# The sums of a relational graph layer: half of the gathered tiles multiplied as two rounded parts with a 0/1 matrix, and a gather ring of 48 places

### Which function is being tuned?

```python
def _rel_graph_conv(h, src, dst, etypes, norm, basis, comp, bias, loop_w, apply_relu):
    n = h.shape[0]                              # 1024 nodes, 512 features, 17408 edges
    hb = jnp.einsum('nd,bdo->bno', h, basis)    # 4 bases
    coef = comp[etypes]                         # 8 relations
    m = coef[:, 0, None] * hb[0][src]
    for b in range(1, basis.shape[0]):
        m = m + coef[:, b, None] * hb[b][src]
    m = m * norm[:, None]                       # one weight for each edge
    agg = jax.ops.segment_sum(m, dst, num_segments=n)
    out = agg + bias + h @ loop_w
    if apply_relu:
        out = jax.nn.relu(out)
    return out
...
h = _rel_graph_conv(emb, src, dst, etypes, edge_norm, basis0, comp0, bias0, loop0, True)
h = _rel_graph_conv(h, src, dst, etypes, edge_norm, basis1, comp1, bias1, loop1, False)
```

### What was edited?

Of each pair, the first tile is summed as before. For the second tile ACT scales the gathered rows by the edges' weights and rounds them to fp32r (`high`), DVE makes the 0/1 matrix without the weights and computes `weight * row - high` (`low`, also fp32r), and PE multiplies the 0/1 matrix with `high` and with `low`, in one pass each. ACT begins with this when the whole table is written. The parts lie in the room where the table was staged, which held eight of the ring's 32 pair places; the ring now has 24 pairs (48 tiles). DVE's loop is unrolled, and makes the matrices of one pair ahead of its `low` part.

```diff
@@ -1615,9 +1615,9 @@
     basis, loop_w, comp, bias = v.basis, v.loop_w, v.comp, v.rel_bias
     HOTS = 16
     EARLY = 24
-    RING = EARLY + 8
-    HOT_STEPS = TILES // HOTS
-    assert 0 < TILES - HOT_STEPS * HOTS and EARLY % 4 == 0 and PAIRS <= v.WORD * v.WORDS
+    RING = EARLY
+    SPLITS = HOTS // 2
+    assert EARLY % 4 == 0 and PAIRS <= v.WORD * v.WORDS
     SHARED = BINS // 2
     POOL_RELS = 2
     POOL_TERMS = POOL_RELS * (BASES - 1)
@@ -1642,27 +1642,27 @@
     more_room = v.weights[:].rearrange("p b k n -> p (b k) n")
     terms = rows_room[:, 0:2 * POOL_TERMS, :].rearrange("p (b r k) d -> p b r k d", b=2, r=POOL_RELS)
 
-    late_room = v.by_dst[:].rearrange("p a n -> p (a n)").rearrange("p (g d) -> p g d", d=D)
-    places = ([rows_room[:, n, :] for n in range(16)] + [more_room[:, n, :] for n in range(8)] + [x[:, n, :] for n in range(BINS)]
-              + [more_room[:, n, :] for n in range(8, 16)] + [h[:, n, :] for n in range(BINS)])
-    X_PLACE = 24
-    X_FREE = 2 * RING + X_PLACE + BINS
-    assert X_FREE <= TILES <= 4 * RING + X_PLACE
-    assert len(places) == 2 * EARLY
-    places += [late_room[:, n, :] for n in range(2 * (RING - EARLY))]
+    places = ([rows_room[:, n, :] for n in range(16)] + [x[:, n, :] for n in range(BINS)]
+              + [more_room[:, n, :] for n in range(16)] + [h[:, n, :] for n in range(BINS)])
+    X_PLACE = 16
+    X_FREE = 4 * RING + X_PLACE + BINS
+    assert X_FREE <= TILES <= 6 * RING + X_PLACE and len(places) == 2 * RING
+    split_room = v.by_dst_exact[:].rearrange("p a n -> p (a n)").rearrange("p (g d) -> p g d", d=D)
+    high = [split_room[:, 2 * n, :] for n in range(SPLITS)]
+    low = [split_room[:, 2 * n + 1, :] for n in range(SPLITS)]
 
     def gathered(pair, q):
         return places[2 * (pair % RING) + q]
     table = v.rel_table
     table_rows = table.rearrange("(r t p) d -> t p r d", r=RELS, p=P)
-    old_weights = [v.w4[:, k * P:(k + 1) * P] for k in range(KT)] + [v.wo[:, k // 2, k % 2, :] for k in range(4)] + [v.up[:, k, :] for k in range(2)]
-    hot = [sb(f"hot{r}", [P, P])[:] for r in range(HOTS - len(old_weights))] + old_weights
+    hot = [sb(f"hot{r}", [P, P])[:] for r in range(SPLITS - 2)] + [v.up[:, k, :] for k in range(2)]
+    hot_exact = [v.w4_exact[:, k * P:(k + 1) * P] for k in range(KT)] + [v.wo_exact[:, k // 2, k % 2, :] for k in range(SPLITS - KT)]
     rows_in = [sem(f"rows_in{r}") for r in range(RING)]
     table_out = [sem(f"table_out{b}") for b in range(2)]
     (turned, kept, based, act_term, dve_mix, pool_mix, hot_set, tile_summed,
-     row_step, out_done, bias_added, table_seen, x_back) = (sem(n) for n in (
+     row_step, out_done, bias_added, table_seen, x_back, high_set, low_set) = (sem(n) for n in (
          "turned", "kept", "based", "act_term", "dve_mix", "pool_mix",
-         "hot_set", "tile_summed", "row_step", "out_done", "bias_added", "table_seen", "x_back"))
+         "hot_set", "tile_summed", "row_step", "out_done", "bias_added", "table_seen", "x_back", "high_set", "low_set"))
     blk = c.enter_context(nc.Block())
 
     @blk.sync
@@ -1753,18 +1753,22 @@
                         k = rel * BASES + b
                         dve.scalar_tensor_tensor(row, ps[:, 4 * (t % 2) + b, :], comp[:, layer, k:k + 1], row, ALU.mult, ALU.add).then_inc(dve_mix, 1)
 
-        def one_hots(i, tiles):
-            for r in range(tiles):
-
-                dve.wait_ge(tile_summed, i * HOTS + r + 1)
-                t = bass.ds(i * HOTS + r, 1)
-                dve.tensor_scalar(hot[r], v.iota1[:], v.list_hot[:, t, 0:1].rearrange("p a b -> p (a b)"),
-                                  v.list_hot[:, t, 1:2].rearrange("p a b -> p (a b)"), ALU.is_equal, ALU.mult).then_inc(hot_set, 1)
-
-        one_hots(0, HOTS)
-        with dve.Fori(1, HOT_STEPS) as i:
-            one_hots(i, HOTS)
-        one_hots(HOT_STEPS, TILES - HOT_STEPS * HOTS)
+        def one_hots(pair):
+            n, slot = 2 * pair, pair % SPLITS
+
+            dve.wait_ge(tile_summed, n + 1)
+            dve.tensor_scalar(hot[slot], v.iota1[:], v.list_hot[:, n, 0:1], v.list_hot[:, n, 1:2], ALU.is_equal, ALU.mult).then_inc(hot_set, 1)
+            dve.wait_ge(tile_summed, n + 2)
+            dve.tensor_scalar(hot_exact[slot], v.iota1[:], v.list_hot[:, n + 1, 0:1], None, ALU.is_equal).then_inc(hot_set, 1)
+
+        one_hots(0)
+        for pair in range(PAIRS):
+            if pair + 1 < PAIRS:
+                one_hots(pair + 1)
+            n, slot = 2 * pair + 1, pair % SPLITS
+            dve.wait_ge(high_set, pair + 1)
+            dve.scalar_tensor_tensor(low[slot], gathered(pair, 1), v.list_hot[:, n, 1:2], high[slot].bitcast(F32),
+                                     ALU.mult, ALU.subtract).then_inc(low_set, 1)
         if layer == 1:
             dve.wait_ge(x_back, 16 * BINS)
             for t in range(BINS):
@@ -1799,6 +1803,14 @@
                         k = rel * BASES + b
                         act.activation(terms[:, t % 2, rel - RELS + POOL_RELS, b - 1, :], ps[:, 4 * (t % 2) + b, :], ACT.Copy,
                                        scale=comp[:, layer, k:k + 1]).then_inc(act_term, 1)
+
+        for b in range(2):
+            act.wait_ge(table_out[b], 32 * BINS // 2)
+        for pair in range(PAIRS):
+            n, slot = 2 * pair + 1, pair % SPLITS
+            act.wait_ge(rows_in[pair % RING], 32 * (pair // RING) + 32)
+            act.wait_ge(tile_summed, n + 1)
+            act.activation(high[slot], gathered(pair, 1), ACT.Copy, scale=v.list_hot[:, n, 1:2]).then_inc(high_set, 1)
         if layer == 0:
             for t in range(BINS):
                 act.wait_ge(bias_added, t + 1)
@@ -1861,11 +1873,14 @@
             pe.reg_alu(word, word, 3, ALU.logical_shift_right)
             at = pe.snap(bin_reg, min_val=0, max_val=BINS - 1)
             pe.wait_ge(rows_in[pair % RING], 32 * (pair // RING) + 32)
-            for q in range(2):
-                n = 2 * pair + q
-                pe.wait_ge(hot_set, n + 1)
-                pe.matmul(ps[:, bass.ds(at, 1), :], hot[n % HOTS], gathered(pair, q),
-                          start=False, stop=False, skip_group_check=True).then_inc(tile_summed, 1)
+            n, slot = 2 * pair, pair % SPLITS
+            out_ = ps[:, bass.ds(at, 1), :]
+            pe.wait_ge(hot_set, n + 1)
+            pe.matmul(out_, hot[slot], gathered(pair, 0), start=False, stop=False, skip_group_check=True).then_inc(tile_summed, 1)
+            pe.wait_ge(hot_set, n + 2)
+            pe.wait_ge(low_set, pair + 1)
+            pe.matmul(out_, hot_exact[slot], high[slot], start=False, stop=False, skip_group_check=True)
+            pe.matmul(out_, hot_exact[slot], low[slot], start=False, stop=False, skip_group_check=True).then_inc(tile_summed, 1)
             if EARLY <= pair < EARLY + (KT - 1) * HALF:
                 n = pair - EARLY
                 own_row(HALF + n // (KT - 1), [1 + n % (KT - 1)])
```

### What does the profiler show before the change?

The page is one execution under the profiler, slowest core; times in us unless marked ns, Lnnn a source line. Parts: engine busy times, 40 slices in busy tenths (PEclk is TensorE's granted clock), DMA queues, the critical chain, the costliest instruction groups (busy, mean ns, idle before and its releaser), DMA issues. The chain is left out here.

```text
span 1524.5 us, 19896 instructions
## 1 busy us (share of the span) xinstructions
PE 1406.5 (92%) x5533; PEld 787.4 (52%) x5540; DVE 1037.5 (68%) x2020; ACT 610.4 (40%) x1506; POOL 829.7 (54%) x1004
## 2 busy tenths in 40 slices
PE   5897789979999999998889899899999989999997
PEld 3674225656666666667346456344344444444443
DVE  8767997538888988887555732599833438994344
ACT  2346875346777777774510111453000036310000
POOL 3877760338777777771000024346777715576774
PEclk9999999989999999999989999899999989999999
DMA  7000000035444444447600030238987723797786
GB/s 275 25 26 28 27 26 18 7 100 133 119 126 123 126 125 121 127 117 140 248 0 0 0 139 28 90 137 313 353 279 211 208 64 115 249 343 225 210 264 179
DMA packets 141181, 207.58 MB, mean 136 GB/s; under 512 B 72768, under 2 KB 74304, under 8 KB 141120
## 3 DMA queue, kind: packets, MB, share of 16 engines
q0 software_dynamic: 40352, 123.02, 27.2%
q1 hardware_dynamic: 100448, 83.73, 17.4%
q10 hardware_dynamic: 320, 0.07, 0.0%
HBM read 147.83 MB, written 58.93 MB: 136 GB/s over the span
## 5 line engine op out<-in xcount | busy, mean ns | idle before, releaser
L1754 DVE SCALAR_TENSOR_TENSOR counts_by_dst<-ps,comp,counts_by_dst 128x512 f32<-128x512 f32 x336 | 222.3, 744 | 32.8 <-ACT counts_by_src L1800 31.2
L1841 PE MATMUL ps<-basis,h_cols 128*128 128x512 f32 x512 | 224.0, 601 | 1.5 <-PEq L1297 1.5
L1194 ACT ACTIVATE hot_y<-hot,slot 128x128 f32<-128x128 f32 x600 | 182.6, 388 | 0.1
L1091 POOL DMA_INDIRECT h_cols<-up_table,nodes x150 | 145.4, 970 | 43.5 <-issue 21.6
L1256 PEld LDWEIGHTS ps<-hot_y,msg 128*128 128x128 f32 x1200 | 157.7, 197 | 21.2 <-issue 1.4
L1841 PEld LDWEIGHTS ps<-basis,h_cols 128*128 128x128 f32 x512 | 98.7, 193 | 125.1 <-issue 120.4
L1256 PE MATMUL ps<-hot_y,msg 128*128 128x128 f32 x1200 | 160.2, 277 | 0.0
L1142 DVE TENSOR_TENSOR counts_by_dst<-counts_by_dst,ps 128x1024 f32 x76 | 92.8, 1221 | 45.0 <-PE ps L1258 44.4
L1258 PE MATMUL ps<-hot_y,msg 128*128 128x384 f32 x300 | 122.4, 490 | 0.0
L1709 POOL DMA_INDIRECT counts_by_src<-rel_table,list_rows x96 | 91.1, 949 | 52.7 <-issue 24.7
L1099 POOL TENSOR_TENSOR vector_y<-h_cols,slot 128x768 f32<-128x768 f32 x75 | 110.9, 1479 | 3.1 <-DMA h_cols<-up_table,nodes 1.6
(11 more groups left out here) (345 smaller groups left out, 2685.2 us busy)
## 6 DMA issues: line engine op xcount, KB each, us to landing
rel_table<-counts_by_dst SPq DMA_DIRECT2D x16, 1024.0 KB, 5.9
rel_table<-counts_by_dst SPq DMA_DIRECT2D x8, 1280.0 KB, 6.4
rel_table<-weights SPq DMA_DIRECT2D x4, 2048.0 KB, 14.0
basis<-in_L_gnn_basis SPq DMA_DIRECT2D x8, 1024.0 KB, 11.4
rel_table<-counts_by_dst SPq DMA_DIRECT2D x8, 768.0 KB, 3.5
edge_slots<-zeros SPq DMA_DIRECT2D x10, 512.0 KB, 4.7
hidden<-edge_slots SPq DMA_DIRECT2D x76, 64.0 KB, 2.3
weights<-in_L_gnn_W SPq DMA_DIRECT2D x4, 1024.0 KB, 11.1
```

Of the source, the lines that this page charges most:

```text
L1091: pool.indirect_dma_start(out=G[:, r, q, :], out_offset=None, in_=v.up_table, in_offset=bass.IndirectOffsetOnAxis(ap=nodes[r][:, q:q + 1], ...
L1194: last = act.activation(hot_y[b][:, q, m, :], hot[r][:, q, :], ACT.Copy, scale=slot[r][:, q, 4 + m:5 + m])
L1754: dve.scalar_tensor_tensor(row, ps[:, 4 * (t % 2) + b, :], comp[:, layer, k:k + 1], row, ALU.mult, ALU.add).then_inc(dve_mix, 1)
L1841: last = pe.matmul(ps[:, 4 * (t % 2) + b, :], hT[:, k, t * P:(t + 1) * P], basis[:, b, k, :], start=(k == 0), stop=(k == KT - 1))
```

### How long did it take before?

| what | value |
|---|---|
| measured, median of 3 | 1523.07 us |
| the profiled execution: its own time, its span | 1526.26 us, 1524.5 us |
| busy in the span: PE, DVE, POOL, ACT | 92%, 68%, 54%, 40% |
| mean granted TensorE clock | 0.972 of full |
| first layer: last gather issued at, last product of the sums ends at | 1222.79 us, 1232.42 us |
| second layer: the sums' products run from, to | 1376 us, 1515.2 us |
| second layer: busy from 1400 to 1500 us: PE, DVE, POOL, ACT | 100.00, 38.54, 75.63, 0.00 us |
| second layer: first addition of x and PSUM on DVE starts at | 1515.23 us |

### What did the forecast say?

The prediction took POOL's late gathers, one every 1.25 us, as the bound behind PE. Its terms, -1 us in the first layer and +4 us in the second, gave +3 us: 1526 us, range 1520 to 1533 us.

### Did it help?

New time over old: 1.0163, so slower.

The changed kernel took 1549.3 us (median of 4 runs, 1547.7 to 1550.3) against 1523.28 us of the kernel before (median of 4): a ratio of 1.0163, with a 95% interval of 1.0142 to 1.0184. It is 26 us slower. The profiled execution took 1547.7 us with a span of 1545.2 us, 20.7 us more than the span of before; these 20.7 us are taken apart here.

What follows compares the result with a forecast made beforehand.

Steps and rivals of the forecast that it cites:

- the bias additions: End of the second layer's sums: DVE's eight additions, 5.0 to 5.5 us, no longer hidden; additions of PSUM begin 4 us later.
- PE's savings: PE in the sums: 75 tiles lose some 0.43 us each, about 32 us per layer, little on a path that can shorten.
- The later start: POOL's first late gather in each layer waits for pair 0's high part, low part and product, some 2.2 us later.
- the landing ahead of them: End of the second layer's sums: the last gather lands 4.0 us after it starts, at 1512.3 us.
- 1 us less for the layer as a whole: First layer's sums: they end at 1231.3 against 1232.4 us, 1 us earlier.
- The change leaves these gathers as they are: POOL's 102 late gathers of the last 51 pairs stay at one every 1.25 us.
- stays under POOL's 2.5 us: DVE in the sums: its new two matrices and low part, about 1.4 us a pair, fit under POOL's 2.5 us.
- the strongest way to slower: DVE's and ACT's SBUF traffic stretches 204 gathers by 0.05 us each: 10 us, 1536 us; slower by over 0.3%: 0.35.

### Why was the prediction wrong?

The forecast was 1526 us, with 1520 to 1533 us as the range; the kernel takes 1549.3 us against 1523.3 before.

**Main cause.** The sums are paced by POOL, which issues 102 indirect gathers for each layer after the table is written, and the new low part on DVE (`weight * row - high`, one for each pair) lengthens those gathers. With the low part alone left out of the changed kernel, it took 1526.8 us. With a DVE operation of the same form (128x512, two inputs in SBUF) added to the old kernel once for each pair from the ninth on, and of the change only the smaller ring and the unrolled DVE loop, the time rose by 43 us. There POOL never waited between late gathers; they took 1.17 us each in the mean in place of 0.95. In the changed kernel the 102 gathers take 135.5 and 134.2 us from first to last, in place of 126.5 and 126.9: 16.3 us of the profiled span's 20.7 us. (Leaving the low part out also hides the bias additions, and starts the late gathers of the second layer 1.1 us sooner, so its 22.5 us are more than the 16.3 us.)

**PE's savings were rightly held worthless.** The forecast said that some 0.43 us of PE for each split tile would come off a path that cannot shorten, as POOL's last gather was issued only 9 us before PE's last product. PE's busy time fell by 31 us and nothing came of it: with the low part left out, and PE's shorter work kept, the kernel took 1526.8 us (one run), no less than the 1524.5 us of the old one beside it.

**The later start was right in kind, and in size nearly so.** It was said that the first late gather must now wait for the first pair's high part, low part and product, 2.2 us in each layer. It came 2.3 and 3.0 us later. With four more pair places in the ring that wait was gone, and the kernel took 1543.4 us in place of 1549.3.

**The bias additions came as said, and the landing ahead of them was put too short.** Eight additions that ran hidden ahead of the last sums were to stand behind the last low part, 5.0 to 5.5 us long, so that the additions of PSUM would begin some 10.7 us after the last gather's issue. They stand there, 4.82 us long, and it took 12.1 us, 3.0 more than before the change. The forecast let the last gather land after 4.0 us, the median; it took 5.68 us, and already 5.57 us in the old kernel. In the first layer the stretch behind the last gather is 1.2 us shorter, as expected of shorter products (the forecast was 1 us less for the layer as a whole, which in the event lost 10.1 us).

**The step that failed** is "The change leaves these gathers as they are". Their number and order stayed, their duration did not. The forecast put the gathers' lengthening at nothing in its sum: it counted DVE's new work as about 1.4 us a pair, which "stays under POOL's 2.5 us", as though the two ran side by side. It kept the contrary as the strongest way to slower, at 0.05 us a gather and 10 us. The runs show 0.08 us a gather (16.3 / 204), and not as an even slowing. Of the changed kernel's 204 late gathers 141 took 1.00 us or less. One that starts inside a low part (0.09 us or more after it) waits and ends 0.82 us after that part, at up to 1.47 us. Twelve of 1.59 or 1.60 us started just before a low part, while DVE was making a 0/1 matrix. The Trainium skill, on the page "SBUF — State Buffer", section "Who interferes with whom", has the rule: "A DVE instruction with two SBUF inputs contends with a GpSimd instruction that reads SBUF". The traces agree as to DVE's side, with 1.42 us for a gather that starts 0.15 us into a low part; no run shows that the gather reads SBUF. The same section tells of a probe in which a tensor_tensor did not stall a DMA, and infers why: it takes the read interface alone, while the making of descriptors needs the write interface. Here a tensor_tensor with both inputs in SBUF held gathers at 1.41 us, and for these gathers the measurement decides.

**What stays open.** What a held gather waits for was not tried; that it reads its list of row numbers from SBUF is likely, not shown. The 0.95 us of a gather that is not held and the 0.82 us after the end of a low part put that need some 0.13 us after its start (an estimate), but low parts that started from 0.02 us before a gather to 0.13 us after it held none, unless a matrix was being made, so the recorded starts do not give the point exactly. How much of the 16.3 us is due to the matrices was not separated: with most of the matrices left out the gathers took as long in total, but over half of that was one gather of 6.2 us in each layer. The measured medians differ by 26 us and the profiled spans by 20.7; the profiled executions were the fastest of the changed kernel (1547.7 us) and one of before that was 3 us above its median (1526.26 us), so the ledger stands for those two.

### What carries over to other kernels?

When one engine is busy to the end, look at the engine that ends second and at its pace: here POOL issued a gather every 1.25 us and ended 9 us before PE, and 31 us less of PE bought nothing. Work that is moved to an idle DVE is not free if it reads two tensors in SBUF while GpSimd issues gathers; in this kernel an operation with one operand in PSUM did not hold gathers, so that form, or a time in which no gathers go out, is worth a try (neither was tried for the low part). Count each gather that starts inside a two-input operation as ending 0.82 us after it. An operation that waits for late data also holds back what stands behind it in its engine's in-order queue, as the bias additions show.

### What did the runs show of the hardware?

- A DVE operation of 128x512 with two fp32 operands in SBUF (0.75 us as scalar_tensor_tensor, 0.69 us as tensor_tensor) makes an indirect gather's issue that starts inside it wait for its end; the issue then ends 0.82 us later (1.25, 1.41 and 1.42 us for 0.95). Over six kernels with such operations, 455 of 457 late gathers that started 0.09 us or more inside one, with 0.13 us or more of it to go, ended 0.81 to 0.84 us after it.
- A 128x128 tensor_scalar (0.28 us) that DVE was making 0.16 us before the gather's start, with such an operation right behind it, went with twelve gathers of 1.59 or 1.60 us in the changed kernel. Away from two-input operations the same tensor_scalars left the late gathers at 1.01 us or less.
- A scalar_tensor_tensor of the same size with one operand in PSUM does not. In the kernel before, table building on DVE runs beside the early gathers, and they keep their 0.95 us (of 84 that started inside such an operation the longest took 1.06 us):

```profile
1363.75 4.69 DVE L1754 SCALAR_TENSOR_TENSOR counts_by_dst<-ps,comp,counts_by_dst 128x512 f32<-128x512 f32 x7
1364.66 0.95 POOL L1709 DMA_INDIRECT weights<-rel_table,list_rows  x1 [0.30 <-issue]
1365.92 0.94 POOL L1709 DMA_INDIRECT h_rows<-rel_table,list_rows  x1 [0.30 <-issue]
```

- The waits can lock in step: with a two-input operation every 1.72 us, gathers settled at 1.41 us each with 0.30 us between, so that every one in that stretch was caught (89 of the 204 late gathers took over 1.35 us), and the kernel lost 43 us to 134 extra operations of 0.7 us.
- Back to back, low parts can shut POOL out for longer. With the matrices left out after the first eight pairs, one gather in each layer took 6.2 us while DVE worked through a backlog of low parts:

```profile
1395.96 6.23 POOL L1709 DMA_INDIRECT counts_by_src<-rel_table,list_rows  x1 [0.30 <-issue]
```
